# Four-layer graph network on one core: tables stored as their halves are ready, earlier loads, in-place bias and product, another order in the edge loop

## The chip, the cores and the metric

The kernel runs on one core of one Trainium2 chip (trn2). The metric is device time in microseconds (us) for one execution, inputs and outputs in the chip's HBM. The core has TensorE (PE, matmuls; PEld is its weight load), VectorE (DVE), ScalarE (ACT), GpSimd (POOL, which here only issues indirect DMAs, the gathers) and SyncE (SP, which issues the plain DMAs). They run side by side and wait for each other through semaphores.

## The reference

Four graph layers on 6250 nodes with 64 features, 206250 directed edges sorted by target node, each followed by `x = layernorm(x + layer(x))`:

```python
# layer 0: one 64x64 weight for each of 32 relations
per_node_rel = segment_sum(x[src], dst * 32 + etype); out = einsum('nri,rio->no', per_node_rel, weight)
# layer 1: three graph convolutions, then an output product
for i in range(3):
    x = relu(segment_sum(norm[:, None] * (x @ Ws[i])[src], dst) + bs[i])
out = x @ W_out + b_out
# layer 2: edge MLP, summed by target, then a GRU cell
m = relu(concat([x[src], x[dst], w]) @ W1.T + b1) @ W2.T + b2
aggr = zeros_like(x).at[dst].add(m); out = gru(aggr, x)
# layer 3: one more normalised convolution with weight and bias
```

## The kernel before, in words

The edges are cut into ET = 1612 tiles of 128 edges. The nodes are padded to NB = 49 blocks of 128. All data are float32 unless said otherwise. The stages follow each other; each `nc.Block()` is one set of programs, one for each engine, and the next block starts when all engines are through with theirs.

**Front** (`front`, L228 on). SP loads a list of firsts, the relation weights (twice, for both halves of the partitions), the node rows `in_x` (L307), the transposed nodes `in_xT` (L308, twice), the edge lists, and 21 small constants. ACT squares the weights (L385) and the rows of x (L387) with a running sum; PE spreads the two sums, DVE and ACT make two scales of them. ACT (`high`) and DVE (`low`) then split weights and xT into two float16 parts, xT in four pieces. PE multiplies 98 units (half a block each), ACT and DVE evict them in turn (L404, L559) and SP stores the relation table block by block (L322), 49 stores of 1 MB. Before its first eviction ACT waits for all small constants (L394), takes absolute values of them, and at unit 23 PE and DVE make bounds of these.

**First pass** (`first_pass`, L579 on). For each edge tile POOL gathers 128 rows of the relation table (L677), in a ring of 33 slots; PE multiplies them with a one-hot matrix and DVE adds the product into a window of `m.acc`. Beside this the edge counts between node blocks are made and stored in fp8 in 13 chunks. Then SP, in a block of its own, loads the rows of x and the edge weights (L2050, L2051); `sums_to_rows` turns the sums, `degrees` and the first `layer_norm` follow.

**Dense layers** (`dense_programs`). The three convolutions of layer 1 are products with the stored counts; SP loads chunk after chunk into three slots of a ring (L844), PE multiplies (L871), 39 chunks in all. After them `transpose_rows`, `project` with W_out into `m.h`, `add_bias` on `m.h` (L1977), and `layer_norm`, whose first step is `m.x += m.h` (L1861).

**Tables** (`tables_by_pairs`). Each layer-2 message needs a row of x times the source part of W1 (the source table, `p_table`) and one times the target part (the target table, `q_table`, with b1 added). The kernel turns x by pairs of blocks (25 turns in 7 banks), then multiplies 49 blocks with both parts at once (256 columns each), ACT and DVE evicting. A second block adds b1 to the whole target half (L1945), stores the source table (L1949), an identity (L1951) and the target table (L1953), and ends when all three have landed.

**Edge MLP and tail** (`edge_mlp_and_tail`). For each edge tile, in the order of the engines' programs:
- POOL gathers 128 source rows (L1497) into one of 33 slots. The indices are staged by ACT in thirds of 11 (`restage`, L1420), each third after the tile sums that used the old slots.
- DVE makes source row + edge weight times a vector (`bias`, L1654) in one of three buffers `act_in`; SP fetches a window of 128 target rows (L1519).
- PE turns the one-hot matrix (`turn`, L1544), adds source and target part (`hide`, L1550 and L1553), and multiplies the ReLU of it with the one-hot (`total`, L1560). ACT copies the turned one-hot (L1426) and does the ReLU (L1432).
- DVE adds the result to a window of the sums (`add`, L1662).

The steps are software-pipelined by hand: in step u PE does `turn(u+3)`, `hide(u+2)`, `total(u)`; ACT `turn(u+3)`, `relu(u+2)`; DVE `bias(u+3)`, `add(u)`, and every 11 tiles `compare`, which makes 11 one-hot matrices (L1645). The ReLU of tile g waits until `total` of tile g-2 is done; `total(g)` until `add(g-3)` is done. Between these steps the GRU cell, a layer norm and layer 3 run block pair by block pair (`tail`, `partial_of`, `partial_add`). The loop is written as Fori over four iterations of 33 tiles.

## Time and profile before

| | us |
|---|---|
| median of 3 runs | 5031.73 (5027.65 to 5033.37) |
| the profiled execution's own time | 5036.67 |
| its span (first to last instruction of the trace) | 5035.0 |

| engine | busy us | share of the span | instructions |
|---|---|---|---|
| PE | 3667.9 | 73% | 21821 |
| DVE | 3142.1 | 62% | 7890 |
| ACT | 2316.4 | 46% | 6368 |
| POOL | 3097.5 | 62% | 3284 |

The two longest stages are the first pass (about 193 to 2207 us) and the edge MLP (about 2829 to 4965 us). Both gather 1612 times on POOL. Shares over the whole span mix stages with different limits: PE's 73% is high in the dense layers and lower in the two gather stages. In a row, the number in front is the start in us from the span's start, the next the length in us; `x2` is how many instructions are merged, and what stands in brackets is how long the engine had been idle and who ended that.

### The profile page before, as it was taken

Reading aid. Unit: us, or ns where it says so; the run is one execution under the profiler, and the core shown is the slowest. Engines: PE = TensorE matmul, PEld = TensorE weight load, DVE = VectorE, ACT = ScalarE, POOL = GpSimd, SP = SyncE. Lnnn points to the kernel's source line nnn. Section 1 sums busy time; section 2 is a strip of 40 time slices with the busy share of each in tenths; the row PEclk is TensorE's granted clock in tenths of the full one; section 3 lists DMA queues with packets and bytes.
Section 4 is the critical chain, followed back from the end, with each engine's and each line's share of the span. In section 5 each row is a group of like instructions: output and inputs, shape, how many; then the busy total and the mean of one; then the engine's idle time right before and its main releaser. Section 6 shows DMA issues by size and latency. Waiting matters only on the chain. (4 is left out here: it accounts for less than half of the span.)

```text
span 5035.0 us, 106073 instructions
## 1 busy us (share of the span) xinstructions
PE 3667.9 (73%) x21821; PEld 2571.8 (51%) x21821; DVE 3142.1 (62%) x7890; ACT 2316.4 (46%) x6368; POOL 3097.5 (62%) x3284
## 2 busy tenths in 40 slices
PE   4666666666666666659997577878878787887885
PEld 1333333333333333334555466666666666666664
DVE  4677777777777777752112566666666666666665
ACT  4566666666666666641100244443434344344442
POOL 3377777777777777730000377777777676777771
PEclk9755555555555555559998799999999999999997
DMA  9521222122212221127672344444444444444442
GB/s 322 214 52 26 52 52 52 27 52 52 52 27 52 52 52 48 30 66 303 269 283 86 111 131 117 130 115 126 115 121 120 111 128 111 125 113 114 127 117 62
DMA packets 420668, 543.09 MB, mean 108 GB/s; under 512 B 91660, under 2 KB 353548, under 8 KB 407484
## 3 DMA queue, kind: packets, MB, share of 16 engines
q1 hardware_dynamic: 314988, 374.70, 22.1%
q0 software_dynamic: 105168, 162.77, 14.4%
q8 instruction: 174, 2.85, 0.3%
q14 instruction: 338, 2.77, 0.2%
HBM read 438.34 MB, written 98.81 MB: 107 GB/s over the span
## 5 line engine op out<-in xcount | busy, mean ns | idle before, releaser
L1497 POOL DMA_INDIRECT store<-p_table,store x1612 | 1523.0, 945 | 1210.8 <-ACT store L1420 739.8
L677 POOL DMA_INDIRECT store<-rel_table,store x1612 | 1522.3, 944 | 553.3 <-issue 490.8
L701 PE MATMUL ps<-store 128*65 128x128 f32 x3224 | 1052.3, 437 | 491.9 <-DMA store<-rel_table,store 339.1
L1550 PE MATMUL ps<-arena,ident 128*128 128x128 f32 x3224 | 708.2, 303 | 341.0 <-DVE arena L1654 292.3
L1432 ACT ACTIVATE store<-ps 128x128 f32<-128x128 f32 x1612 | 448.9, 278 | 1071.3 <-PE ps L1560 1005.0
L701 PEld LDWEIGHTS ps<-store 128*65 128x65 f32 x3224 | 496.6, 212 | 863.5 <-DVE arena L751 608.4
L1662 DVE TENSOR_TENSOR arena<-arena,ps 128x128 f32 x1612 | 461.5, 286 | 685.5 <-PE ps L1560 570.7
L641 ACT CAST arena<-ps 128x392 fp8e4<-128x392 f32 x784 | 799.9, 1020 | 0.0
L751 DVE TENSOR_TENSOR arena<-arena,ps 65x128 f32 x1612 | 451.8, 280 | 540.3 <-PE ps L701 415.4
L1550 PEld LDWEIGHTS ps<-arena,ident 128*128 128x128 f32 x3224 | 508.0, 198 | 508.3 <-ACT store L1432 274.1
L639 ACT ACTIVATE arena<-ps,less 128x392 bf16<-128x392 f32 x784 | 460.2, 587 | 635.0 <-PE ps L692 600.4
L1553 PE MATMUL ps<-arena,store 128*128 128x128 f32 x3224 | 647.0, 284 | 0.7 <-ACT store L1426 0.7
L1560 PE MATMUL ps<-arena,store 128*128 128x128 f32 x3224 | 647.1, 284 | 0.3 <-ACT store L1432 0.3
L1654 DVE SCALAR_TENSOR_TENSOR arena<-ps,attr,store 128x128 f32<-128x128 f32 x1612 | 558.9, 347 | 42.7 <-issue 23.2
L692 PE MATMUL ps<-keys,los 128*128 128x98 bf16 x3136 | 405.1, 280 | 207.9 <-DVE keys L735 203.7
L732 DVE TENSOR_TENSOR los<-ps,rel 128x512 bf16<-128x512 f32 x784 | 533.3, 680 | 0.1
L1544 PE MATMUL ps<-ident,arena 128*128 128x128 f32 x1612 | 461.4, 286 | 74.2 <-ACT store L1426 36.9
L1553 PEld LDWEIGHTS ps<-arena,store 128*128 128x128 f32 x3224 | 513.3, 201 | 0.9 <-ACT store L1426 0.9
L1426 ACT COPY store<-ps 128x128 f32<-128x128 f32 x1612 | 425.1, 264 | 190.7 <-PE ps L1544 181.2
L1560 PEld LDWEIGHTS ps<-arena,store 128*128 128x128 f32 x3224 | 510.6, 200 | 0.5 <-issue 0.5
L692 PEld LDWEIGHTS ps<-keys,los 128*128 128x128 bf16 x3136 | 289.0, 136 | 387.4 <-DVE keys L735 253.7
L735 DVE TENSOR_TENSOR keys<-ps,attr 128x392 bf16<-128x392 f32 x784 | 432.8, 552 | 0.0
(210 smaller groups left out, 3266.3 us busy)
## 6 DMA issues: line engine op xcount, KB each, us to landing
arena<-counts SPq DMA_DIRECT2D x36, 3136.0 KB, 10.3
arena<-q_table SPq DMA_DIRECT2D x1612, 64.0 KB
rel_table<-arena SPq DMA_DIRECT2D x49, 1024.0 KB, 5.9
counts<-arena SPq DMA_DIRECT2D x12, 3136.0 KB
arena<-counts SPq DMA_DIRECT2D x24, 1536.0 KB
store<-rel_table,store POOLq DMA_INDIRECT x1612
store<-p_table,store POOLq DMA_INDIRECT x1612
arena<-in_xT SPq DMA_DIRECT2D x2, 1568.0 KB, 20.5
```

Source lines behind the costliest of these rows:

```text
L641: act.copy(kept_counts[:, :, v * WIN:(v + 1) * WIN].rearrange("p h (q n) -> p q h n", n=PAIR), sums.rearrange("p (q h n) -> p q h n", n=PA ...
L677: pool.indirect_dma_start(feat[:, u, 0:D], None, table, bass.IndirectOffsetOnAxis(ap=stage[:, u:u + 1], axis=0)).then_inc(landed[u], 16)
L692: k = nc.tensor.matmul(m.ps[:, 4 + v % 4, j * PKEYS:(j + 1) * PKEYS], m.los[:, v % 2, j, :], m.keys[:, v % 2, j, :], start=True, stop=True)
L701: nc.tensor.matmul(m.ps[0:D + 1, u % 3, 0:P], feat[:, u, :], onehot[:, u, :], start=True, stop=True).then_inc(summed, 1)
L732: dve.tensor_tensor(m.los[:, v % 2, :, :], lo_iota.unsqueeze(1).broadcast_to([P, SLOTS, P]), m.pair_lo[:, bass.ds(w * SLOTS, SLOTS)].unsqu ...
L1497: pool.indirect_dma_start(feat[:, u, :], None, p_table, bass.IndirectOffsetOnAxis(ap=stage[:, u:u + 1], axis=0)).then_inc(landed[u], 16)
L1544: nc.tensor.transpose(m.ps[:, 2, 0:P], onehot[:, u % RING0, :], m.ident[:]).then_inc(spread, 1)
L1550: nc.tensor.matmul(m.ps[:, 4 + (odd + u) % 2, 0:HID], m.ident[:], act_in[:, u % 3, :], start=True, stop=False)
L1553: nc.tensor.matmul(m.ps[:, 4 + (odd + u) % 2, 0:HID], turned_hot[:, (odd + u) % 2, :], window_q[:, u % THIRD, :], start=False, stop=True). ...
L1560: nc.tensor.matmul(m.ps[:, bank_of[u % 3], 0:P], act_out[:, (odd + u) % 2, :], onehot[:, u, :], start=True, stop=True).then_inc(summed, 1)
L1654: dve.scalar_tensor_tensor(act_in[:, u % 3, :], wc, m.attr[:, bass.ds(g, 1)], feat[:, u % RING0, :], op0=ALU.mult, op1=ALU.add).then_inc(b ...
L1662: dve.tensor_tensor(window, window, m.ps[:, bank_of[u % 3], 0:P], ALU.add).then_inc(added, 1)
```

## The change

It has five parts.

1. **Front.** The rows of x are not loaded there; xT is loaded in its four pieces, ACT squares the pieces, and PE spreads five sums. ACT's wait for the small constants moves from before unit 0 to unit 21, the bound from unit 23 to 35 (DVE: 22 to 34).
2. **Loads early.** The rows of x are loaded by SP inside the first pass, behind the store of its second chunk. The block for x and the edge weights is gone: the edge weights and the first chunk of counts are loaded by SP beside `sums_to_rows`.
3. **Output bias and product in place.** In the dense layers DVE adds b_out to `m.x` once its start-up work is done; `project_onto` adds the product out of PSUM into `m.x`, and `layer_norm` starts without an update.
4. **Tables.** One block: PE turns four pairs ahead, multiplies the source part as pairs are placed, then the target part; ACT and DVE evict the source, DVE adds b1 while it evicts the target. SP stores the identity, then both tables in two halves each (blocks 0 to 23, 24 to 48) as they are ready, and waits for none of them. POOL waits for the source halves before its first gather, SP and DVE for the target's.
5. **Edge MLP.** PE's order in step u is `total(u)`, `turn(u+3)`, `hide(u+2)`; `act_in` has four buffers and DVE is one tile further ahead (`bias(u+4)`); ACT stages the first indices at the start of the block instead of behind the gate weights.

```diff
@@ front
-            sp.dma_start(x_rows.rearrange("p (b d) -> p b d", d=D), a["x"].rearrange("(b p) d -> p b d", p=P)).then_inc(x_landed, 16)
-            for rows in (slice(0, D), slice(D, P)):
-                sp.dma_start(xf[rows, :], a["xT"]).then_inc(xT_landed, 16)
+            for k, (lo, hi) in enumerate(pieces):
+                for rows in (slice(0, D), slice(D, P)):
+                    sp.dma_start(xf[rows, lo * P:hi * P], a["xT"][:, lo * P:hi * P]).then_inc(xT_landed[k], 16)
...
-            act.wait_ge(x_landed, 16)
-            act.activation(x_parts[:, 0:NB * D], x_rows, ACT.Square, accum_out=squares[:, 1:2]).then_inc(squared, 1)
+            for k, (lo, hi) in enumerate(pieces):
+                act.wait_ge(xT_landed[k], 32)
+                act.activation(x_parts[:, lo * P:hi * P], xf[:, lo * P:hi * P], ACT.Square,
+                               accum_out=squares[:, 1 + k:2 + k]).then_inc(squared, 1)
...
-            act.wait_ge(loaded, total)
-            act.activation(size_w, m.w1[:], ACT.Abs).then_inc(sized, 1)
-            act.activation(size_b, m.b1[:], ACT.Abs).then_inc(sized, 1)
             for u in range(units):
+                if u == 21:
+                    act.wait_ge(loaded, total)
+                    act.activation(size_w, m.w1[:], ACT.Abs).then_inc(sized, 1)
+                    act.activation(size_b, m.b1[:], ACT.Abs).then_inc(sized, 1)
@@ first_pass, sync
                 sp.dma_start(counts[c], m.ring_words[:, c % 2, 0:words]).then_inc(stored[c % 2], 16)
+                if c == 1:
+                    sp.dma_start(m.x[:], x_rows).then_inc(m.loaded, 16)
@@ dense_programs, vector
         rest(NC - 1, 0, NC - 1)
+        dve.wait_ge(s.united, groups0 + NC)
+        dve.tensor_tensor(m.x[:], m.x[:], per_feature(m.bout[:]), ALU.add)
@@ edge_mlp_and_tail, scalar
+            for h in range(3):
+                restage(0, h)
             act.wait_ge(t.weights_made, 3)
...
-            for h in range(3):
-                restage(0, h)
@@ edge_mlp_and_tail, gpsimd / sync
+            pool.wait_ge(m.tables.source_stored, 32)
             gather(0)
...
+            sp.wait_ge(m.tables.target_stored, 48)
             pairs_of(sp, iteration)
@@ edge_mlp_and_tail, tensor
                 for u in range(n):
+                    total(i, phase, u)
                     if more or u + 3 < n:
-                        turn(i, odd, u + 3)
+                        turn(i, phase, u + 3)
                     if more or u + 2 < n:
-                        hide(i, odd, u + 2)
-                    total(i, odd, u)
+                        hide(i, phase, u + 2)
@@ edge_mlp_and_tail, vector
-                wait(dve, hidden, g - 2)
-                dve.scalar_tensor_tensor(act_in[:, u % 3, :], wc, m.attr[:, bass.ds(g, 1)],
+                wait(dve, hidden, g - 3)
+                dve.scalar_tensor_tensor(act_in[:, (phase + u) % 4, :], wc, m.attr[:, bass.ds(g, 1)],
...
-                    if more or u + 3 < n:
-                        bias(i, odd, u + 3)
+                    if more or u + 4 < n:
+                        bias(i, phase, u + 4)
...
+            dve.wait_ge(m.tables.source_stored, 32)
+            dve.wait_ge(m.tables.target_stored, 48)
             for h in range(RING0 // few):
                 compare(0, h)
@@ project_onto (new), vector
+            for g, blocks in enumerate(groups):
+                dve.wait_ge(m.multiplied, groups0 + g + 1)
+                some = rows[:, blocks[0]:blocks[-1] + 1, :]
+                dve.tensor_tensor(some, some, m.ps[:, g, 0:len(blocks) * D].rearrange("p (n d) -> p n d", d=D), ALU.add
+                                  ).then_inc(m.copied[0], 1)
@@ tables_by_pairs, tensor
+            turn(0)
+            for g in range(len(turns)):
+                if g + 1 < len(turns):
+                    turn(g + 1)
+                for at in (2 * g, 2 * g + 1):
+                    if at < len(groups):
+                        source(at)
+            for k in range(len(groups)):
+                at = len(groups) + k
...
+                rows_of(at, m.wab[:, HID:2 * HID]).then_inc(w.target, 1)
@@ tables_by_pairs, sync
+            sp.dma_start(q_table[NP:NP + P, :], m.ident[:]).then_inc(w.target_stored, 16)
+            low, high = parts_of(p_table)
+            for k in range(2):
+                sp.wait_ge(w.source_copied[k], half // 2)
+            sp.dma_start(low, p[:, 0:first, :]).then_inc(w.source_stored, 16)
+            for k in range(2):
+                sp.wait_ge(w.source_copied[k], copied_before(len(groups), k))
+            sp.dma_start(high, p[:, first:NB, :]).then_inc(w.source_stored, 16)
+            low, high = parts_of(q_table[0:NP, :])
+            sp.wait_ge(w.target_biased, half)
+            sp.dma_start(low, q[:, 0:first, :]).then_inc(w.target_stored, 16)
+            sp.wait_ge(w.target_biased, len(groups))
+            sp.dma_start(high, q[:, first:NB, :]).then_inc(w.target_stored, 16)
@@ build
-        with nc.Block() as block:
-            @block.sync
-            def _(sp):
-                sp.dma_start(m.x[:], a["x"].rearrange("(b p) d -> p b d", p=P)).then_inc(m.loaded, 16)
-                sp.dma_start(m.attr[:], a["attr"]).then_inc(m.loaded, 16)
+        def first_loads(sp):
+            sp.dma_start(m.ring_words[:, 0, :], counts[0]).then_inc(m.dense.arrived[0], 16)
+            sp.dma_start(m.attr[:], a["attr"]).then_inc(m.loaded, 16)
...
-            project(nc, m, m.wout[:], m.h, D)
-            add_bias(nc, m, m.h[:], m.bout[:])
-            layer_norm(nc, m, m.h[:])
+            project_onto(nc, m, m.wout[:], m.x)
+            layer_norm(nc, m, None)
             tables_by_pairs(nc, m, p_table, q_table)
```

## Rows read from the trace of the kernel before

**Rows 1.** Busy time by stretch: engines' busy us, granted PE clock, DMA share, GB/s.
```profile
core 0: us, PE busy (x) PEld busy (x) DVE busy (x) ACT busy (x) POOL busy (x), PEclk, DMA share, GB/s
193.00:2206.00 2013.00, 1314.39 (x6397) 763.67 (x6394) 1474.63 (x3329) 1273.11 (x2506) 1522.02 (x1612) 0.51 0.19 46
2952.00:3300.00 348.00, 280.76 (x2003) 237.18 (x2003) 231.35 (x684) 146.44 (x602) 262.77 (x279) 0.97 0.46 124
3300.00:4900.00 1600.00, 1292.72 (x9062) 1093.25 (x9061) 1044.87 (x3083) 653.59 (x2702) 1137.28 (x1204) 0.95 0.44 119
```
**Rows 2.** Timeline of POOL: first and last of the 1612 gathers of both passes.
```profile
192.73 0.94 POOL L677 DMA_INDIRECT store<-rel_table,store  x1 [62.54 <-ACT store L632]
...
2204.88 0.95 POOL L677 DMA_INDIRECT store<-rel_table,store  x1 [0.30 <-issue]
...
2828.69 0.94 POOL L1497 DMA_INDIRECT store<-p_table,store  x1 [622.86 <-ACT store L1420]
...
4938.66 0.94 POOL L1497 DMA_INDIRECT store<-p_table,store  x1 [0.30 <-issue]
```
**Rows 3.** Timeline of DVE: first bias and last add of the edge MLP.
```profile
2831.39 0.24 DVE L1654 SCALAR_TENSOR_TENSOR arena<-ps,attr,store 128x128 f32<-128x128 f32 x1
...
4964.78 0.29 DVE L1662 TENSOR_TENSOR arena<-arena,ps 128x128 f32 x1
```
**Rows 4.** Waits from 3300 to 4900 us: total us, times, longest us.
```profile
DVE arena L1662 <- PE ps L1560: 427.5, 737, 2.6
...
PE ps L1550 <- DVE arena L1654: 211.5, 253, 1.9
...
POOL store L1497 <- ACT store L1420: 113.3, 75, 4.9
```
**Rows 5.** Timeline of DVE around one compare; the adds before and after it.
```profile
3496.54 0.29 DVE L1662 TENSOR_TENSOR arena<-arena,ps 128x128 f32 x1 [0.21 <-PE ps L1560]
3496.74 1.62 DVE L1645 TENSOR_TENSOR arena<-ps,local 128x1408 f32<-128x1408 f32 x1
3498.28 0.34 DVE L1654 SCALAR_TENSOR_TENSOR arena<-ps,attr,store 128x128 f32<-128x128 f32 x1
3499.81 0.29 DVE L1662 TENSOR_TENSOR arena<-arena,ps 128x128 f32 x1 [1.19 <-PE ps L1560]
```
**Rows 6.** Timeline: PE's turn of neighbouring tiles, first at the start, then later.
```profile
2834.01 0.42 PE L1544 MATMUL ps<-ident,arena 128*128 128x128 f32 x1
...
2835.61 0.42 PE L1544 MATMUL ps<-ident,arena 128*128 128x128 f32 x1
...
3447.60 0.27 PE L1544 MATMUL ps<-ident,arena 128*128 128x128 f32 x1
...
3448.38 0.27 PE L1544 MATMUL ps<-ident,arena 128*128 128x128 f32 x1
```
**Rows 7.** Timeline of the front up to its first store.
```profile
17.75 2.82 ACT L387 ACTIVATE store<-arena 128x3136 f16<-128x3136 f32 x1 [5.95 <-DMA arena<-in_x]
...
25.04 2.35 DVE L546 SCALAR_TENSOR_TENSOR arena<-arena,scale 128x2048 f16<-128x2048 f32 x1 [2.07 <-ACT arena L391]
...
33.60 1.68 ACT L382 ACTIVATE store<-arena,scale 128x1664 f16<-128x1664 f32 x1 [8.60 <-DMA arena<-in_xT]
...
37.42 5.91 PE L370 MATMUL ps<-arena,store 128*128 128x512 f16 x16 [16.12 <-DVE store L443]
...
51.20 8.64 SPq L322 DMA_DIRECT2D rel_table<-arena  x5
```
**Rows 8.** Timeline between first pass and dense layers: PE's starts, ACT's first low part.
```profile
2220.07 21.14 PE L1801 MATMUL ps<-ident,arena 65*128 65x65 f32 x98 [9.74 <-PEq L2047]
...
2269.36 0.42 ACT L887 ACTIVATE store<-arena 128x256 f16<-128x256 f32 x1 [0.16 <-DVE arena L912]
...
2278.14 12.05 PE L871 MATMUL ps<-arena,store 128*128 128x512 fp8e4 x48 [36.93 <-DMA arena<-counts]
```
**Rows 9.** Timeline: bias add, start of the tables, start of the edge MLP block.
```profile
2741.89 3.43 DVE L1977 TENSOR_TENSOR arena<-arena,bout 128x3136 f32<-128x3136 f32 x1 [0.32 <-PEq L1792]
...
2767.27 8.44 PE L1801 MATMUL ps<-ident,arena 128*128 128x128 f32 x50 [25.96 <-PEq L1858]
...
2812.72 0.29 DVE L1754 COPY ps<-iota 128x128 f32<-128x128 f32 x1 [17.64 <-PEq L1942]
```
**Rows 10.** DMA view, 2786 to 2814 us in 40 slices: GB/s of both tables' stores.
```profile
GB/s 0 0 0 0 62 297 288 290 291 290 291 289 289 292 291 289 290 290 290 283 252 289 290 289 291 290 290 292 290 289 290 291 291 290 289 291 253 0 0 4
```

More of the change, by code:

```diff
@@ L226, in alloc @@
     t.projected, t.scaled = sem("sums_projected"), sem("sums_scaled")
+    w = m.tables = Mem()
+    w.turned, w.placed = sem("pairs_turned"), sem("pairs_placed")
+    w.source, w.source_copied = sem("source_rows"), [sem("dve_source_copied"), sem("act_source_copied")]
+    w.target, w.target_biased = sem("target_rows"), sem("target_biased")
+    w.source_stored, w.target_stored = sem("source_stored"), sem("target_stored")
     t.upper_rows = sem("upper_rows")
@@ L245, in front @@
     x_parts = m.x_parts
-    x_rows = m.h.rearrange("p b d -> p (b d)")
     at = 2 * R * D
@@ L1368, in edge_mlp_and_tail @@
     few = THIRD
-    assert RING0 % few == 0
     words = PER * P // 4
@@ L1520, in iteration @@
                                  ).then_inc(fetched[u % THIRD], 16)
-                    if k is not None and u == 2 and not odd:
+                    if k is not None and u == 2 and not phase % 2:
                         if not isinstance(k, int) or k > 1:
@@ L1764, in _ @@
             dve.memset(partial, 0.0).then_inc(t.added, 1)
-            for u in range(3):
+            for u in range(4):
                 bias(0, 0, u)
@@ L1792, in products, with _ @@
     with nc.Block() as block:
+        if loads is not None:
+            @block.sync
+            def _(sp):
+                loads(sp)
         @block.tensor
@@ L1835, in project, with project_onto, _, sums_to_rows @@
              lambda b, n: out[:, b:b + n, :].rearrange("p b d -> p (b d)"))
-def sums_to_rows(nc, m, k, w, out, width):
+def project_onto(nc, m, w, rows):
+    per = BANK // D
+    groups = [range(g, min(g + per, NB)) for g in range(0, NB, per)]
+    groups0, copies0 = m.groups, m.copies[0]
+    m.groups += len(groups)
+    m.copies[0] += len(groups)
+    with nc.Block() as block:
+        @block.tensor
+        def _(pe):
+            for g, blocks in enumerate(groups):
+                for j, b in enumerate(blocks):
+                    p = nc.tensor.matmul(m.ps[:, g, j * D:(j + 1) * D], m.xT[:, b * P:(b + 1) * P], w, start=True, stop=True)
+                p.then_inc(m.multiplied, 1)
+        @block.vector
+        def _(dve):
+            for g, blocks in enumerate(groups):
+                dve.wait_ge(m.multiplied, groups0 + g + 1)
+                some = rows[:, blocks[0]:blocks[-1] + 1, :]
+                dve.tensor_tensor(some, some, m.ps[:, g, 0:len(blocks) * D].rearrange("p (n d) -> p n d", d=D), ALU.add
+                                  ).then_inc(m.copied[0], 1)
+def sums_to_rows(nc, m, k, w, out, width, loads=None):
     products(nc, m, "sums", width, BANK // width, lambda b: [(m.acc[0:k, b * P:(b + 1) * P], w)],
-             lambda b, n: out[:, b:b + n, 0:width])
+             lambda b, n: out[:, b:b + n, 0:width], loads=loads)
 def per_node(t):
@@ L1854, in layer_norm @@
     total, mean, rstd = m.st
-    step, stored, steps0, stored0 = m.step, m.stored[0], m.steps, m.stores[0]
-    m.steps += 10
+    step, stored, steps0, stored0 = m.step, m.stored[0], m.steps - (update is None), m.stores[0]
+    m.steps = steps0 + 10
     m.stores[0] += 0 if out_dram is None else 32
@@ L1860, in _ @@
         def _(dve):
-            dve.tensor_tensor(m.x[:], m.x[:], update, ALU.add).then_inc(step, 1)
-            dve.wait_ge(step, steps0 + 1)
+            if update is not None:
+                dve.tensor_tensor(m.x[:], m.x[:], update, ALU.add).then_inc(step, 1)
+                dve.wait_ge(step, steps0 + 1)
             dve.tensor_reduce(total[:], m.x[:], axis=AX.X, op=ALU.add).then_inc(step, 1)
@@ new lines, in tables_by_pairs, with bank, sums_of, rows @@
+    turns = [range(j, min(j + 4, PAIRS + 1)) for j in range(0, PAIRS + 1, 4)]
+    groups = [range(b, min(b + 8, NB), 2) for k in range(0, NB, 8) for b in (k, k + 1) if b < NB]
+    def bank(at):
+        return 2 + at % 6
+    def sums_of(at):
+        n = len(groups[at % len(groups)])
+        return m.ps[:, bank(at), 0:n * HID].rearrange("p (n d) -> p n d", d=HID)
+    def rows(table, at):
+        g = groups[at]
+        return table[:, g[0]:g[-1] + 1:2, :]
+    def copied_before(at, k):
+        return len(range(k, at, 2))
```

157 lines of the change are left out of this document (108 added, 49 removed).

## The prediction

> **What bounds the kernel now.** I read the windows first, then POOL's timeline at the edges of the two gather stages, the waits inside the second, and last the timelines of the short stages between. The windows show two stages of over 2000 us, each with all 1612 gathers [rows 1]. In the first pass the gathers follow each other without a gap: (2204.88 - 192.73) / 1611 = 1.249 us each, 0.94 of work and 0.30 between two [rows 2]. That is POOL's own pace. In the edge MLP the same count takes (4938.66 - 2828.69) / 1611 = 1.310 us. The windows say where it slows: up to 3300 us there are 279 gathers in 348 us, 1.247 each, POOL's pace; from 3300 to 4900 us 1204 in 1600, 1.329 each [rows 1]. There POOL waits for ACT's staging of indices, 113.3 us in 75 waits, and staging waits for tile sums [rows 4]: the ring of 33 slots is full and POOL is held back by the engines that use the rows. These (I call them the consumer) are far behind at the end too: last gather at 4938.66, last add at 4964.78, some 20 tiles later [rows 2, 3]. So from 3300 us on the bound is the consumer, at (4965.07 - 2831.39) / 1612 = 1.324 us a tile [rows 3].
>
> No engine of the consumer is full. From 3300 to 4900 us a tile costs PE 1292.72 / 1204 = 1.07 us of busy time, DVE 0.87, ACT 0.54 [rows 1], and in an undisturbed stretch PE goes from one tile to the next in 3448.38 - 3447.60 = 0.78 us [rows 6]. The time goes in waits between them: DVE's add for PE's total, 427.5 us, PE's hide for DVE's bias, 211.5 us [rows 4]. One place shows the pattern. A compare holds DVE for 1.6 us; only then comes the bias that PE's next hide needs, and behind that hide stands, in PE's order, the total that DVE's next add needs. From add to add it is 3.27 us [rows 5].
>
> **The edge loop.** The new order is the old circle of three steps, with `total(u)` one hide earlier. Three things follow. The ReLU of a tile waits for `total` two tiles back; before, PE did that total after the tile's hide, now ahead of it, so the ReLU starts as soon as the hide is done. `total(u)` no longer stands behind `hide(u+2)` and its bias. And DVE's bias is one tile further ahead. When a compare starts after `add(u)`, PE still has hides u+2 to u+4 and totals up to u+3 to do. That is two to three steps of 0.78 us, 1.6 to 2.3 us, against 1.6 of compare and 0.3 of bias: the hole closes, or nearly. What gets tighter is ReLU to total. Before, a total came two steps after its hide, now one, and the ReLU (0.28 us and two hand-overs) has 0.78 us. That is enough while ACT is free; behind a table load it is not, but the ring covers such single waits. I put the consumer at 1.0 to 1.2 us a tile: its least by PE is 1.07, its most 1.324, no gain. I take 1.1, as it is nearest to PE's row. The exact value doesn't matter as long as it is under POOL's 1.249, for then POOL is the bound. The gathers last 1611 x 1.249 = 2012.1 us, as in the first pass. The last add follows the last gather by some 8 us: landing, bias, hide, ReLU, total, add; in the trace of before it was 26.4. From first gather to last add it is now 2136.4 us (2828.69 to 4965.07), then 2020.1: **116.3 us** less, between 100 (some staging waits left) and 119.
>
> **Between layer norm and first gather.** Before: PE starts the turns at 2767.27, the edge block starts at 2812.72, the first gather at 2828.69 [rows 2, 9]; the indices were staged behind the gate weights and two of DVE's large fills. Count from the start of the turns. PE's passes: 50 turns, 98 source, 98 target. The turns took 8.44 us, partly at the low clock [rows 9]; seven passes make a tile of the edge loop in 0.78 us, 0.11 each [rows 6], so 196 passes are 21.8 us. PE is done at 30.3, the source part at 19.4 plus an eviction, say 20.3. The stores move 290 GB/s [rows 10]: a half of 1.6 MB takes 5.6 us, and 2 for start and landing. The second source half lands at 28. The first target half is issued at about 26, the second at about 31.5, and SP waits for neither: the block ends at about 32. ACT stages at once, POOL gathers from 33.2. Before it was 2828.69 - 2767.27 = 61.4. Gain **28.2 us**. The upper bound is 31 (PE less slow than assumed). The lower is 19: SP's issue held up behind a store in flight as long as one half lasts, 5.6 us, and the PE order waiting on ACT's copies for some 3 more. What the cover costs if it goes: DVE and SP wait for the target table, which lands at about 40, and DVE's fill of the sums, which is in front of that wait, ends at about 32 + 7.5. They meet; a few us there are covered, since the consumer starts, as before, 2831.39 - 2812.72 = 18.7 us after the block [rows 3, 9], 15 tiles behind POOL and within the ring.
>
> **Output bias and product.** The bias add of 3.43 us and its block change of 0.3 go, and so does the update add of the layer norm, the same shape, 3.43 [rows 9]: **7.2 us**. The adds out of PSUM take the place of copies and lie beside PE's product; only the last, of one block, is open, as its copy was. The new add of b_out, again 3.43, is on DVE behind its start-up work, while PE has 12.05 us of chunk 0 ahead before DVE gets anything [rows 8]: nothing. At worst it costs its 3.43.
>
> **Loads.** PE idles 9.74 us before the sums, while SP pushes the loads of x and weights into its queue [rows 8]; a block change without them takes some 1.5 us, so **8 us** go (5 if the block change is dearer). Beside the sums, 21.14 us on PE, SP has one chunk and the weights to load: hidden. The chunk is what PE waits for at 2278.14; the first low part is ready at 2269.36 + 0.42 = 2269.8 and the following ones come faster than PE uses them. Gain **8.3 us** [rows 8]; the next chunk, now first in that queue, lands when chunk 0 did, 2278.1, and PE is busy until 2281.9. Lower bound 5. The load of x in the first pass lies beside gathers; consumer and ring take it up: 0, at most 3 us lost.
>
> **Front.** The x rows, 1.6 MB, are out of the queue ahead of xT. xT landed at 33.6 and x at 17.75 [rows 7]. By then weights (1.0 MB), x and xT (3.2) had moved, 5.8 MB in 33.6 us, and a part of the edge lists beside them; I take 0.21 MB per us, so xT is complete 7.7 us earlier, at 25.9. But the scale now hangs on it. One piece to square: 1.6 (from 2.82 for the whole [rows 7]). From the old square's end, 20.6, to the low weights' end, 27.4, it was 6.8, and one reduction more, 0.3; then the low part of piece 0, 2.1 as between 35.3 and PE's start at 37.42 [rows 7]. PE starts at 25.9 + 1.6 + 7.1 + 2.1 = 36.7. Then two units of four matmuls (5.91 / 16 = 0.37 each, 3.0 us) and an eviction of 1.1: the first store at about 41, not 51.2 [rows 7]. From there the stores follow at DMA's pace, as before: **10 us**, between 4 (the small loads still fill the queue) and 14.
>
> **Sum.** 116.3 + 28.2 + 7.2 + 8 + 8.3 + 10 = 178.0 us. The profiled execution took 5036.67, so 4858.7 with a profile. The median of the runs shown is 5031.73, 4.9 less: 5031.73 - 178 = **4854 us**. From the unknowns: at most 119 + 31 + 7.2 + 8.5 + 8.3 + 14 = 188, at least 100 + 19 + 3.8 + 5 + 5 + 1 = 134: 4844 to 4898.
>
> **Rivals.**
> *The consumer stays the bound.* For it: no engine was full before and yet a tile took 1.324; the order moves waits and removes no work, and ReLU to total is tighter. Against it: PE's 0.78 in quiet stretches, and that the largest waits are just those that the order touches. The consumer would start at 2767.3 - 33.5 (the gains ahead) + 32 + 18.7 = 2784.5 in the old span. At 1.324 a tile it ends at 4918.8, 46 us earlier than 4965: 4985 us. At 1.28 it is 4915; under 2020 - 18.7 = 2001 us for 1612 tiles, 1.242 a tile, POOL takes over.
>
> *TensorE's clock falls in the edge loop.* This is the one on the other side. The first pass has the granted clock at 0.51 throughout, with PE waiting for gathers; the edge loop has 0.95 to 0.97 [rows 1]. If waiting for gathers brings the low level, a tile costs what it did in the first microseconds of the loop, 2835.61 - 2834.01 = 1.6 us [rows 6]. Each such tile costs 0.35 more than POOL's pace; the 178 us are used up after some 510 of 1612, and with all of them the end is at 2784.5 + 1612 x 1.6 + 70 = 5434 in span. Against it: from 2952 to 3300 us the gathers already came at POOL's pace and the clock was 0.97, with PE busy 81% of the time; nothing takes work from PE. The Trainium skill ("TensorE: Matmul & The Clock Gate", section "HAM oscillation — how this bites in real kernels") says that a kernel whose PE waits for DMA between bursts falls to the low rate again and again. By that rule this would be the likely end; the row at 0.97 speaks against it here.
>
> *The overlap around the tables and the front isn't had.* SP's queue holds each issue until the store before it is nearly out, and the constants still hold the first store: 19 instead of 28 and 0 to 4 instead of 10, 15 to 19 us less, 4870 to 4873. For it: before the sums PE already waited some 8 us for SP's issue of two loads [rows 8]. It is inside the range.
>
> **How the numbers follow.** Forecast, POOL the bound and most of the overlap: 0.70 (4842 to 4868). Overlap missing: 0.11. Consumer still the bound in part or whole (4875 to 4985): 0.14. Clock: 0.03. Something else, a wait that the change adds and I don't see: 0.02. The range leaves out the slow half of the third case and the last two: 4836 to 4905. A measurement of this kernel can tell about 0.2%, 10 us, from no change; all but the clock and the unseen case are past that: faster 0.96, same 0.01, slower 0.03.
>
> **What would show it.** In the changed profile the gathers of the edge MLP should stand 1.249 us apart to the end, with no waits for staging but at the start; DVE's bias should wait for landed rows, which it hardly did. The last add should come within some 10 us of the last gather, the first gather some 33 us after the turns begin, PE's first chunk right at the first low part, the first table store near 41 us. If the gathers are still at 1.3 with staging waits, the first rival is right; if the granted clock in the loop is near 0.5, the second. The forecast is wrong if the time is above 4905.

## The result, and the profile after

The changed kernel took 4865.12 us (median of four runs, 4852.92 to 4871.44), the kernel before beside it 5029.92. The ratio is 0.967, 95% interval [0.9646, 0.9692]. Five more runs later gave 4853.44 (4851.57 to 4870.4), ratio 0.966 [0.9639, 0.9676]. The forecast was 4854 us, its range 4836 to 4905. The profiled execution took 4852.92 us with a span of 4850.6, 184.4 less than the 5035.0 of before. That sets a long execution of the kernel before against a short one of the changed kernel, so it is more than the medians differ by. I take its sum first, and then why the nine runs spread over 20 us.

The windows of the changed kernel (columns as in [rows 1]):

```profile
2952.00:3300.00 348.00, 296.12 (x2093) 256.40 (x2094) 240.51 (x729) 167.96 (x630) 262.97 (x279) 0.94 0.46 126
3300.00:4770.00 1470.00, 1242.29 (x8851) 1071.67 (x8850) 999.39 (x3005) 700.97 (x2637) 1111.23 (x1178) 0.95 0.47 127
```

Behind 3300 us POOL now does 1178 gathers in 1470 us, 1.248 us each. Before it was 1.329 [rows 1]. The clock is still 0.95. Its timelines, the first and last gather of both passes and DVE's first bias (four in one line) and last add, which answer to [rows 2, 3]:

```profile
180.45 0.94 POOL L688 DMA_INDIRECT store<-rel_table,store  x1 [61.46 <-ACT store L643]
...
2191.54 0.94 POOL L688 DMA_INDIRECT store<-rel_table,store  x1 [0.30 <-issue]
...
2761.26 0.94 POOL L1513 DMA_INDIRECT store<-p_table,store  x1 [568.78 <-ACT store L1436]
...
2780.57 1.02 DVE L1672 SCALAR_TENSOR_TENSOR arena<-ps,attr,store 128x128 f32<-128x128 f32 x4
...
4773.81 0.95 POOL L1513 DMA_INDIRECT store<-p_table,store  x1 [0.30 <-issue]
...
4780.63 0.29 DVE L1680 TENSOR_TENSOR arena<-arena,ps 128x128 f32 x1
```

The edge MLP's gathers stand (4773.81 - 2761.26) / 1611 = 1.2493 us apart, and the last add comes 7 us behind the last gather. It was 26 us [rows 2, 3]. DVE's first bias comes 19.3 us behind the first gather; before it came 2.7 us behind. The waits of the changed kernel from 3300 to 4770 us (total, times, longest):

```profile
POOL store L1513 <- issue: 357.9, 1174, 0.3
...
DVE arena L1672 <- DMA store<-p_table,store: 218.5, 258, 3.4
...
PE ps L1568 <- DVE arena L1672: 111.3, 187, 2.0
...
DVE arena L1680 <- PE ps L1578: 82.1, 116, 2.6
```

POOL waits for nothing but its own 0.3 us between two gathers: the staging waits (113.3 us before, [rows 4]) are gone. DVE now waits for rows to land. The bound has passed from the engines that use the rows to the one that fetches them. This is a handover, so the next microsecond saved on DVE or PE in this loop is worth nothing.

The stages ahead, from the timelines of the changed kernel, which answer to [rows 7 to 9]:

```profile
23.83 1.48 ACT L394 ACTIVATE store<-arena 128x1536 f16<-128x1536 f32 x1 [2.04 <-DMA arena<-in_xT]
...
34.44 7.87 PE L376 MATMUL ps<-arena,store 128*128 128x512 f16 x25 [8.39 <-DVE store L454]
...
39.25 2.67 SPq L328 DMA_DIRECT2D rel_table<-arena  x2
...
2198.80 21.14 PE L1826 MATMUL ps<-ident,arena 65*128 65x65 f32 x98 [1.76 <-PEq L604]
...
2248.33 11.82 PE L886 MATMUL ps<-arena,store 128*128 128x512 fp8e4 x48 [28.38 <-ACT store L902]
2256.45 3.42 DVE L947 TENSOR_TENSOR arena<-arena,bout 128x3136 f32<-128x3136 f32 x1
...
2730.41 3.75 PE L2007 MATMUL ps<-ident,arena 128*128 128x128 f32 x16 [18.95 <-PEq L1907]
...
2742.70 0.39 SPq L2071 DMA_DIRECT2D p_table<-arena  x1
...
2747.79 8.58 PE L2013 MATMUL ps<-wab,arena 64*128 64x128 f32 x116
...
2750.20 0.37 SPq L2074 DMA_DIRECT2D p_table<-arena  x1
...
2757.80 2.07 SPq L2079 DMA_DIRECT2D q_table<-arena  x1
...
2760.32 0.29 DVE L1772 COPY ps<-iota 128x128 f32<-128x128 f32 x1 [2.54 <-PEq L1999]
```

Each term of the sum is the difference of two such starts, each taken from the start before it:

| term | forecast | from the two traces | measured |
|---|---|---|---|
| front | 10 | 192.73 - 180.45 | 12.3 |
| block ahead of the sums | 8 | 2027.34 to 2018.35, first gather to PE's sums | 9.0 |
| chunk 0 | 8.3 | 58.07 to 49.53, sums to dense start | 8.5 |
| bias and product | 7.2 | 489.13 to 482.08, dense start to turns | 7.0 |
| tables | 28.2 | 61.42 to 30.85, turns to first gather | 30.6 |
| edge loop | 116.3 | 2136.38 to 2019.66, first gather to last add | 116.7 |
| sum | 178.0 | the tail is 0.2 shorter too | 184.4, unrounded |

### The profile page after: what moved, and what is told of

It is laid out like the page before. It is cut to its first block and busy times, and to the rows that moved or that the text cites. A ratio compares the mean times of both kernels' runs of the same rounds, so it can differ in the third digit from the quotient of the medians.

```text
span 4850.6 us, 106159 instructions
## 1 busy us (share of the span) xinstructions
PE 3645.0 (75%) x21919; PEld 2590.0 (53%) x21919; DVE 3108.1 (64%) x7896; ACT 2408.0 (50%) x6369; POOL 3097.2 (64%) x3284
## 5 line engine op out<-in xcount | busy, mean ns | idle before, releaser
L1568 PE MATMUL ps<-arena,ident 128*128 128x128 f32 x3224 | 687.8, 296 | 164.2 <-DVE arena L1672 150.8
L1578 PE MATMUL ps<-arena,store 128*128 128x128 f32 x3224 | 665.4, 289 | 100.5 <-DVE arena L1680 62.6
L1571 PE MATMUL ps<-arena,store 128*128 128x128 f32 x3224 | 645.4, 283 | 0.0
L1578 PEld LDWEIGHTS ps<-arena,store 128*128 128x128 f32 x3224 | 531.9, 199 | 178.7 <-DVE arena L1680 85.8
L1571 PEld LDWEIGHTS ps<-arena,store 128*128 128x128 f32 x3224 | 511.0, 200 | 0.0
```

The lines of the kernel that those rows point to most:

```text
L1568: nc.tensor.matmul(m.ps[:, 4 + (phase + u) % 2, 0:HID], m.ident[:], act_in[:, (phase + u) % 4, :], start=True, stop=False)
L1571: nc.tensor.matmul(m.ps[:, 4 + (phase + u) % 2, 0:HID], turned_hot[:, (phase + u) % 2, :], window_q[:, u % THIRD, :], start=False, stop=Tr ...
L1578: nc.tensor.matmul(m.ps[:, bank_of[u % 3], 0:P], act_out[:, (phase + u) % 2, :], onehot[:, u, :], start=True, stop=True).then_inc(summed, 1)
```

## The experiments

All edit the changed kernel. Where no other number is given, a time is compared with 4853 us, the lowest level at which the changed kernel's own runs stand (**The spread**, below).

**Both edits of the edge loop undone.**

```diff
-                    total(i, phase, u)
                     turn(i, phase, u + 3)   # where there is one
                     hide(i, phase, u + 2)
+                    total(i, phase, u)
...
-                        bias(i, phase, u + 4)
+                        bias(i, phase, u + 3)
```

> The changed kernel with both edits of the edge loop undone: total(u) again behind hide(u+2) on TensorE, the bias again three tiles ahead; the fourth buffer stays but is not used to run ahead. Theory (the loop's gain of 117 us comes from these two edits): the consumer goes at 1.324 us a tile again, from a first bias at 2780.6 to 2780.6 + 1612 x 1.324 = 4914.9, 134 us later than now: 4999 us, with staging waits on POOL again. Rival (the earlier start and the other order of staging already put POOL ahead, so the loop edits are worth little): 4865 to 4885 us. Second rival (the consumer's pace depends on the ring being full): in between, 4930 to 4980.

Measured: 4969.6 us (4961.51 to 4973.11), ratio 0.988 [0.9861, 0.9896]. Its waits from 3300 to 4770 us:

```profile
DVE arena L1680 <- PE ps L1578: 404.0, 687, 1.8
...
PE ps L1568 <- DVE arena L1672: 196.8, 235, 1.9
...
POOL store L1513 <- ACT store L1436: 98.0, 60, 4.7
```

The pattern of [rows 4] is back, and 117 us with it. A tile takes (4897.83 - 2781.08) / 1612 = 1.313 us here, not 1.324, so the 4999 us expected were too many, and the time fell into the second rival's range, though not by its mechanism. The difference is where the count starts: the first bias now comes 19.3 us behind the first gather and not 2.7. From first gather (2761.79) to last add the loop takes 2136.0 us here and took 2136.4 in the kernel before. An earlier start thus brings nothing to the loop itself, and nearly two thirds of the change's gain (116.7 of 184.4) are these two edits.

**Only the order undone, and only the distance undone** (the first and the second hunk of the diff above, each by itself).

> Only TensorE's order undone, turn, hide, total; the bias stays four tiles ahead. Theory (total standing behind hide, so behind the bias, was the hole, and the distance of the bias covers part of it): a tile at about 1.27 to 1.30 us, 2780.6 + 1612 x 1.285 - 4780.9 = 71 us later: 4935 us. Rival (the fourth buffer alone closes the hole, since the bias is there when the hide comes): POOL stays the bound, 4865 us. Rival (the order alone was the change, the buffer does nothing): 4999 us, as with both undone.

> Only the distance of the bias undone, three tiles ahead instead of four; the order total, turn, hide stays. Theory: total(u) no longer waits for the hide's bias, so the hole at a compare is smaller but not gone: 1.25 to 1.28 us a tile, 4865 to 4910 us, middle 4880. Rival (the order alone is enough): POOL the bound, 4865 us. Rival (the order is worth nothing without the distance): 4999 us.

Measured: 4852.75 us (4851.1 to 4853.39) and 4853.09 (4851.56 to 4853.59). My theory fell in both cases: either edit alone takes the loop to POOL's pace. In time the two don't add up, since each is already past the point where POOL takes over. Neither version beats the lowest level of the change by more than the measurement can tell.

**The consumer's own pace.** To see beyond that point the gather was made cheaper: a plain load of 128 rows that lie together, from the same engine.

```diff
-                    pool.indirect_dma_start(feat[:, u, :], None, p_table,
-                                            bass.IndirectOffsetOnAxis(ap=stage[:, u:u + 1], axis=0)
-                                            ).then_inc(landed[u], 16)
+                    pool.dma_start(feat[:, u, :], p_table[u * P:(u + 1) * P, :]).then_inc(landed[u], 16)
```

> In the edge MLP each gather by index is a plain load of 128 rows that stand together, of the same size, also issued by GpSimd, so the output is not the reference's. It shows the pace of the engines that use the rows, if the loads are cheaper to issue. Theory (consumer's own pace is what is left when VectorE's 303 us of waits for rows are taken out of 1.249 x 1612): (2013 - 303) / 1612 = 1.06 us a tile, loop 300 us shorter, 4560 us; my forecast said 1.0 to 1.2, taken 1.1, which would be 4613 us. Rival (VectorE's waits are slack that other waits would fill): 1.15 to 1.249, 4700 to 4853 us. If plain loads cost GpSimd as much, 4853 us and nothing is learnt.

> The same plain loads with TensorE's order undone (turn, hide, total; the bias four tiles ahead); the output is not the reference's. With gathers it ran at GpSimd's pace too, with waits for rows on VectorE of 244 us. Theory (the order is worth something once GpSimd is out of the way): (2013 - 244) / 1612 = 1.10 us a tile, 4610 us, some 60 us above the changed order. Rival (the two orders are alike once the bias is early): the same time as the changed order within 10 us.

> The same plain loads with both edits of the loop undone; the output is not the reference's. Theory (there the consumer sets the pace, 1.31 us a tile, so cheaper gathers bring nothing): 4960 to 4970 us, as with gathers. Rival (the gathers themselves slow the consumer, by traffic or by stalls when the ring runs empty or full): 4700 to 4900 us.

Measured: 4557.8, 4660.5 and 4972.5 us (two runs each). From 3300 to 4400 us, for the changed order, the order undone, and both undone, each from its own trace:

```profile
3300.00:4400.00 1100.00, 996.59 (x7779) 906.12 (x7779) 869.40 (x2638) 610.92 (x2316) 544.38 (x1034) 0.99 0.53 150
```

```profile
3300.00:4400.00 1100.00, 962.01 (x7290) 853.79 (x7288) 826.82 (x2488) 527.45 (x2178) 509.62 (x968) 0.96 0.49 139
```

```profile
3300.00:4400.00 1100.00, 887.93 (x6281) 749.57 (x6280) 727.78 (x2144) 455.79 (x1875) 440.11 (x836) 0.96 0.42 119
```

The fifth number with its count is POOL: 1034, 968 and 836 loads in the same 1100 us. From first bias to last add a tile takes 1.056 us, 1.123 and 1.304. For the changed order the theory's 1.06 and its 4560 us were met almost exactly: there DVE's waits for rows really were slack. For the order undone the same working gave 1.10 and 4610 us, 50 us too few, so not all of those waits were slack there. The order is worth 0.067 us a tile beside the distance, but only to a faster POOL. With the gather in place it is spare room. The third kernel gained little from cheap loads. Its median is no lower than with gathers (4969.6); in its trace the time from first load to last add is 2121.9 us against 2136.0, 14 us or 0.7% less, which a late start of the loop, explained below, hid. So the gathers were hardly a part of its bound.

**The tables' stores waited for**, as before.

```diff
             sp.dma_start(high, q[:, first:NB, :]).then_inc(w.target_stored, 16)
+            sp.wait_ge(w.source_stored, 32)
+            sp.wait_ge(w.target_stored, 48)
```

> The changed kernel with SyncE waiting for all stores of both tables before the block ends, as before; nothing else. In the profile of the changed kernel the last store is issued at 2757.8 with an issue of 2 us, and one half takes about 5.6 us at 290 GB/s after 2 of start: it lands at about 2767 to 2768. Theory (the overlap of the stores with the next block is part of the 30.6 us): block change at 2768.5 and not 2760.3, first gather 7 to 9 us later, and the time 8 us more, 4873 us. Rival (the target stores are hidden anyway, since VectorE waits for them and the consumer sets the end): the time stays at 4865 us, as the last gather sets it only if POOL is the bound; if the start moves and the end does not, POOL was not the bound.

Measured: 4861.86 us (4861.8 to 4862.31), 9 more. The edge block starts 38.0 us behind the turns instead of 29.9. Each microsecond of start arrives at the end, as it must when POOL sets the pace to the last tile. Only these 9 us of the 30.6 were undone by themselves. The rest is read from the two traces: from turns to block start 45.45 us became 29.91, and from block start to first gather 15.97 became 0.94, since ACT now stages the indices first. So about half of the gain is the staging, not the tables' order.

**The front, the loads, and bias with product undone**, one at a time: scales from the x rows with a whole xT, as before; x and the edge weights in a block of their own and chunk 0 loaded by the dense stage; copies, `add_bias` and the layer norm with its add.

```diff
-            project_onto(nc, m, m.wout[:], m.x)
-            layer_norm(nc, m, None)
+            project(nc, m, m.wout[:], m.h, D)
+            add_bias(nc, m, m.h[:], m.bout[:])
+            layer_norm(nc, m, m.h[:])
```

> Only the front undone: the scales from the x rows, which are loaded ahead of a whole xT, and the bound in the middle as before. Theory (the front's gain is 12.3 us, as the first gather of the first pass moved, and all of it arrives at the end since GpSimd is the bound from there): first gather of the first pass at 192.7, the time 4853 + 12.3 = 4865 us. Rival (the stores' pace, not the start of the products, sets the first gather; the gain came from the changed place of the bound): 4853 to 4858 us.

> Only the loads undone: x and the edge weights loaded in a block of their own behind the first pass, the counts of chunk 0 by the dense stage. Theory (9.0 us from the block before the sums and 8.5 us from chunk 0, as the two starts moved in the trace, all on the path): 4853 + 17.5 = 4870.5 us, the load of x beside the gathers costing nothing. Rival (the load of x in the first pass does cost GpSimd or the consumer something, so undoing gives it back): 4865 to 4868. Rival (chunk 0's load was hidden by the layer norm): 4862 us.

> Only the output bias and product undone: the product's copies to another buffer, the bias in a block of its own, the layer norm with its add. Theory (two adds of 3.43 us and a block change of 0.3): 4853 + 7.1 = 4860 us. Rival (the bias add moved into the dense layers costs there what it saves): 4857 us.

Measured medians 4867.19, 4873.16 and 4866.31 us; each kernel's runs spread over 5 to 19 us, so the least ones and the traces say more. The least are 4864.08, 4870.66 and 4858.49, which is 12.5, 19.1 and 6.9 above the changed kernel's least, 4851.57. In the traces the first pass of the first starts at 194.15 instead of 180.45. From first gather of that pass to turns the changed kernel takes 2550.0 us, the second 2566.5 and the third 2556.8: 16.5 and 6.8 more. Front and product are as the sum has them. The loads are worth 16.5 by the trace and 19.1 by the least run, against 17.5 in the table; that is as near as these spreads allow. The x load beside the gathers cost nothing that shows: in the trace without it the gathers of the first pass stand 1.248 us apart as well. The profiled executions of the first two kernels, 4876.10 and 4875.3 us, are longer than their edits explain; they come back below.

**The spread.**

> The changed kernel as it is, once more. Its first four times were 4852.9 to 4871.4 us, while the three kernels with one edit undone, which also ran at GpSimd's pace, gave times within 3 us of each other. Theory (a kernel bound by GpSimd's gathers has a steady time, and what spread in the first runs was no property of the change): all times 4851 to 4855 us, so 0.965 of the kernel before. Rival (the order together with the longer distance brings some runs above GpSimd's pace, by 7 to 19 us): the spread comes again, median 4860 to 4868, and the other two orders are better than the change.

Measured: 4853.44, 4851.57, 4870.4, 4852.74 and 4866.1 us. The spread comes again. The rival puts it into the edge loop. Against it, the kernel that waits for the tables' stores has both edits of the loop and gave four times within 0.5 us. And a profile of another kernel shows a delay ahead of the loop: in the third kernel with plain loads, which has the old loop, the first load of rows came at 2772.9 us though the turns began on time. TensorE's granted clock was 0.50 there from 2731 to 2761 us. So I put 25 products of the turns' shape, which nobody reads, beside both layer norms ahead of dense work.

```diff
+                for at, n in ((0, 6), (3, 5), (4, 4), (5, 5), (6, 1), (9, 4)):
+                    if at:
+                        pe.wait_ge(step, steps0 + at)
+                    for _ in range(n):
+                        nc.tensor.matmul(m.ps[:, 7, 0:P], m.ident[:], m.ident[:], start=True, stop=True)
```

> The changed kernel with 25 small TensorE products, whose result nobody reads, beside each of the two layer norms that stand ahead of dense work (the first, and the one before the tables), paced by VectorE's steps. Reason: in one kernel's profile TensorE's granted clock was 0.50 until about 2761 us, through all 50 turns and most of the source rows, and its first gather stood at 2772.9 instead of 2761.3; in the others it was 0.72 to 0.85 in the first 10 us of the turns and 1.00 after. Theory (the runs of the changed kernel at 4866 to 4871 us are those in which the clock rises late in the tables, and beside a busy TensorE it is up from the first turn): the turns at 1.00 from the start, 35 passes more in the first 10 us, about 3.4 us, and 1 to 2 us at the start of the dense layers: 4848 us, and no run above 4852. Rival (it is not the clock that spreads the runs): some runs again at 4866 to 4871. Rival on the other side (the products stand in the way of the first turn, or the clock falls between them): 4853 to 4857 us, the clock at 0.50 again when the turns start.

Measured: 4863.19 us (4852.65 to 4866.38). The cure failed. Windows of this kernel over its second layer norm:

```profile
2712.00:2717.00 5.00, 3.45 (x17) 3.17 (x17) 4.61 (x5) 0.00 (x0) 0.00 (x0) 0.56 0.00 0
2717.00:2722.00 5.00, 2.92 (x16) 2.44 (x14) 2.87 (x1) 2.10 (x1) 0.00 (x0) 0.78 0.00 0
2722.00:2727.00 5.00, 3.28 (x13) 2.71 (x12) 3.90 (x3) 0.96 (x2) 0.00 (x0) 0.50 0.00 0
2727.00:2731.00 4.00, 2.14 (x10) 1.86 (x9) 3.60 (x2) 0.00 (x0) 0.00 (x0) 0.50 0.00 0
```

The clock rose in the second of them, the products then took less time, PE stood idle for 2 us in 5, and the clock fell again before the turns. But its profiled execution, 4866.38 us, is one of the long ones, and so it shows one cause. The tables in it, first the changed kernel's, then this one's:

```profile
2731.00:2741.00 10.00, 10.00 (x70) 9.29 (x71) 1.38 (x2) 3.52 (x6) 0.00 (x0) 0.77 0.03 8
2741.00:2751.00 10.00, 10.00 (x105) 9.28 (x105) 3.65 (x7) 3.69 (x7) 0.00 (x0) 1.00 0.52 159
2751.00:2761.00 10.00, 5.37 (x78) 5.18 (x75) 7.46 (x16) 0.41 (x3) 0.00 (x0) 0.93 0.94 282
```

```profile
2731.00:2741.00 10.00, 10.00 (x47) 9.33 (x49) 0.69 (x1) 2.34 (x4) 0.00 (x0) 0.50 0.03 8
2741.00:2751.00 10.00, 10.00 (x51) 9.10 (x51) 1.38 (x2) 2.34 (x4) 0.00 (x0) 0.50 0.14 44
2751.00:2761.00 10.00, 10.00 (x55) 9.10 (x56) 1.78 (x3) 2.02 (x4) 0.00 (x0) 0.50 0.37 114
2761.00:2775.00 14.00, 8.65 (x103) 8.46 (x101) 9.46 (x19) 0.99 (x4) 1.35 (x2) 0.87 0.82 240
```

The same instructions in this stretch, the same start, PE without a gap in both: 105 passes in the second 10 us at 1.00, 51 at 0.50. The first gather comes 42.4 us behind the turns (2773.35 - 2730.95) and not 30.9. That is 11.6 us, and 4852.9 + 11.6 is 4864.5, near the runs at 4863 to 4866.

Two other delays stand in kept traces, in kernels with one edit undone. The first is the same late clock, in the tail behind the last add. The first 40 us of it, changed kernel, then the one with the loads undone (4875.3 us):

```profile
4780.00:4800.00 20.00, 11.32 (x59) 7.23 (x57) 10.10 (x31) 4.91 (x11) 0.00 (x0) 0.66 0.15 40
4800.00:4820.00 20.00, 10.97 (x86) 9.26 (x85) 16.22 (x20) 0.00 (x0) 0.00 (x0) 0.86 0.01 2
```

```profile
4796.00:4816.00 20.00, 11.31 (x38) 7.05 (x36) 8.20 (x27) 4.91 (x11) 0.00 (x0) 0.50 0.15 41
4816.00:4836.00 20.00, 17.42 (x107) 14.27 (x106) 11.95 (x22) 0.00 (x0) 0.00 (x0) 0.82 0.00 1
```

From last add to end it takes 76.0 us instead of 69.7, 6.3 more. The second is POOL's own pace: in the profiled execution with the front undone (4876.10 us) a gather takes 0.947 us in the median and not 0.944, and the gathers of the two stages last 2015.1 and 2017.5 us against 2011.1 and 2012.6, together 8.9 us more. The front has no part in that, as its shortest run, 4864.08, is where the 12.3 us put it.

Late in the tables, late in the tail, and both, give 4864.5, 4859.2 and 4870.8 us. The long runs of the changed kernel are 4859.7, 4866.1, 4870.4, 4870.54 and 4871.44. The sums fit all but one of them within 1 us, but no trace of these five exists, so this is an estimate and not shown; slower gathers could stand in for a part of it. What decides in which execution the clock rises late is open as well. The 12 runs of the three steady kernels (each edit of the loop undone singly, and the stores waited for) all stayed within 1.7 us of their medians. They ran on one chip, and the five later runs of the changed kernel and the kernel with the added products ran on two others. Whether the chip matters was not tested.

## Why the prediction was right, and where it wasn't

**The bound.** Right: gathers 1.2493 us apart to the end, no staging waits, DVE waiting for landed rows, the last add 7 us behind. The consumer's pace was put at 1.1 us; with plain loads in place of gathers it is 1.056.

**How the edge loop gets there.** Wrong, though the term came out at 116.7. The step was that "the hole closes, or nearly", the hole from add to add around a compare [rows 5]. It does not. I took all compares between 3300 and 4300 us from DVE's timelines: the hole is 3.38 us on average before, 3.62 in the changed kernel, 3.25 with plain loads in the changed order and 3.33 with both edits undone. What differs is what follows. DVE's adds and one compare, first in the changed order with plain loads:

```profile
3500.26 0.28 DVE L1678 TENSOR_TENSOR arena<-arena,ps 128x128 f32 x1
3500.45 1.62 DVE L1661 TENSOR_TENSOR arena<-ps,local 128x1408 f32<-128x1408 f32 x1
3503.02 0.29 DVE L1678 TENSOR_TENSOR arena<-arena,ps 128x128 f32 x1 [0.69 <-issue]
...
3504.01 0.29 DVE L1678 TENSOR_TENSOR arena<-arena,ps 128x128 f32 x1
3504.57 0.29 DVE L1678 TENSOR_TENSOR arena<-arena,ps 128x128 f32 x1
```

then with both edits undone:

```profile
3498.62 1.62 DVE L1661 TENSOR_TENSOR arena<-ps,local 128x1408 f32<-128x1408 f32 x1
3501.60 0.29 DVE L1678 TENSOR_TENSOR arena<-arena,ps 128x128 f32 x1 [1.11 <-PE ps L1576]
...
3502.59 0.29 DVE L1678 TENSOR_TENSOR arena<-arena,ps 128x128 f32 x1
3503.86 0.29 DVE L1678 TENSOR_TENSOR arena<-arena,ps 128x128 f32 x1 [0.70 <-PE ps L1576]
```

The four adds behind the hole stand 0.79 us apart on average in the first kernel and 1.21 in the second. The changed kernel with gathers has 0.92, the kernel before 1.23. The compare still stops DVE's adds, but with a bias or a total in hand the other engines go on in the meantime, and DVE finds finished totals when it comes back. Of the 2.8 us from compare to compare between those two kernels (11.7 against 14.5), the four adds explain 1.7; the other 1.1 stays open. That the edits prevent the stop was argued from the order of instructions and is refuted. That they let the loop catch up behind it is what the timelines show. Which of the semaphores limits the old loop there was not separated.

**That both edits work together.** The working added up what follows from the order and from the distance to close one hole. Either edit alone was enough for POOL's pace, so of the 116.7 us neither has a share of its own.

**Tables.** Forecast 28.2, measured 30.6. The mis-sized term is PE's pass: 0.11 us was the edge loop's step divided by seven, which has waits in it; 116 passes took 8.58 us, 0.074 each. The low clock at the start cost some of this back. PE was through 26.0 us behind the start of the turns (2747.79 + 8.58 - 2730.41), and not 30.3. The bound below, 19 us, is what the late clock gives: 61.4 - 42.4 = 19.0. I had that number from other causes (SP's issue held up), and they did not occur: no issue in the block took over 2.1 us. The issue behind it did: the first small load of the edge block took 5.35 us on SP, beside DVE's fills, and cost nothing visible.

**Front.** xT was complete at 23.8 us, not 25.9, and this is nearly the whole of the 2.3 us missed. From there, 10.6 us to PE's start (10.8 forecast), 4.8 to the first store (4.3).

**Loads, bias and product.** 9.0, 8.5 and 7.0 against 8, 8.3 and 7.2. The block change behind the first pass leaves PE 1.76 us of wait (1.5 assumed); the new add of b_out at 2256.45 lies beside the dense products and cost nothing.

**The rivals.** *The consumer stays the bound* is what the kernel with both edits undone does, at 4970 us and not 4985. The 15 us come from the start of the count: 1.324 us a tile was measured from a bias 2.7 us behind the first gather, and the rival used it from one 17.5 us behind. *TensorE's clock falls in the edge loop* did not come: 0.94 and 0.95, with PE busy 85% of both windows. The Trainium skill ("TensorE: Matmul & The Clock Gate", section "HAM oscillation — how this bites in real kernels") describes a kernel whose PE falls back to the low rate at each wait for DMA between bursts. The trace doesn't show that here: PE's waits for the bias, and so for rows, are 0.60 us on average and 2.0 at most, and the clock stayed high. The clock mattered elsewhere, ahead of the loop, in the tables. *The overlap not had* put the tables at 19 and the front at 0 to 4. One profiled execution has the first, through the clock and not through SP's queue; no trace has the second.

**The median.** 5031.73 less 178 gave 4854. The changed kernel's shortest runs are at 4852; its medians are 4853 and 4865. Between medians the gain was 180 us in one set and 165 in the other. That one median came within 1 us of the forecast is in part luck: the terms gave 6 us more than forecast between the two profiled executions, the profiled one of before was 5 us above its median, and in one set of the two the long runs were the minority. The forecast had no term for a spread of its own, and one execution stood for all of them.

## What to carry to other kernels

When two groups of engines are within a few per cent of each other, ask of an edit not what it saves but where the other group takes over; everything past that point is spare, and two edits that each cross it look worthless when undone one by one. To measure what is behind such a bound, make the bounding instruction cheap (a plain load for a gather) and leave the rest: the waits of the next engine for it had forecast that pace within 1% in one order of the loop and 2% in the other, where the 2% were 50 us. Before a single profile is taken for a kernel, look whether its runs stand at several levels, and compare the granted clock of each short dense stage.

## What the runs showed of the hardware

- A gather of 128 rows of 512 bytes costs POOL 0.944 to 0.947 us in the median and 0.305 between two, in every kernel here; a plain load of the same bytes costs it 0.534. The Trainium skill ("GPSIMD Engine Reference", section "8. Key points") names this engine as the only one for indirect transfers, so by it the 1.249 us can't be shared with another engine. No run here tried one.
- TensorE's granted clock also falls while PE is busy. In the output product, changed kernel, windows as before:

```profile
2692.00:2697.00 5.00, 4.58 (x32) 4.61 (x32) 0.73 (x2) 0.12 (x1) 0.00 (x0) 0.77 0.00 0
2697.00:2702.00 5.00, 5.00 (x25) 5.00 (x25) 1.38 (x2) 0.00 (x0) 0.00 (x0) 0.50 0.00 0
2702.00:2707.00 5.00, 5.00 (x26) 5.00 (x25) 0.69 (x1) 0.00 (x0) 0.00 (x0) 0.50 0.00 0
```

  It comes from the transposes at the high level and drops to 0.50 with no gap in PE's work around the drop; the 98 passes take 19.04 us. The sums stage, also without a gap, takes 21.14 us at 0.50 throughout. Both are on the path and neither kernel changes that. Nothing was tried against it.
- The same stage, with the same instructions, ran 30 us at 0.50 in two profiled executions (of the kernel with the products added and of the old loop with plain loads) and rose within its first 10 us in the changed kernel. Products put ahead of it at a loose pace did not prevent that.
- POOL's gathers have a spread of their own: 0.947 us instead of 0.944 in one profiled execution, 8.9 us over 3224 of them.
